# Experts' beginning reordered: packed products of the shared unit between the router's steps, its low halves on GpSimd

### What does this kernel compute?

```python
def ffn(h):                                   # h: layernormed tokens, 2048 x 128
    affinity = sigmoid(h @ router_w)          # 64 experts
    top_scores, top_idx = top_k(affinity, 8)
    top_w = top_scores / (sum(top_scores) + 1e-9)
    router_mask = scatter(top_w, top_idx)     # 2048 x 64, zero where not chosen
    shared = (silu(h @ shared_gate_w) * (h @ shared_up_w)) @ shared_down_w      # 64 wide
    act = silu(h @ expert_gate[e]) * (h @ expert_up[e])                         # 64 wide, for each e
    return shared + sum_e (act * router_mask[:, e]) @ expert_down[e]

x = x + 0.5 * ffn(layernorm(x))
x = x + attention(layernorm(x))
x = x + 0.5 * ffn(layernorm(x))
```

### What was edited?

The shared unit's gate and up weights are loaded side by side as one 128-wide block, so that one triple of products gives gate in rows 0 to 63 and up in rows 64 to 127 of one bank; Silu, product, high, low and down then work on 64 rows. `low` of the shared unit moves from VectorE to GpSimd (`shared_low`), with a semaphore of its own. On TensorE the shared steps 0 and 1 stand ahead of the logits of chunks 2 and 3. On VectorE `choose`, `product` and `add_up` are interleaved. On ScalarE all four Sigmoids stand behind the Silus of steps 0 and 1 and ahead of those of steps 2 and 3. The rest of the diff renumbers semaphore counts.

```diff
@@ SyncE @@
             sp.dma_start(raw[0][:, 0, 0:WIDE], w["sgate"]).then_inc(loaded[0], 16)
-            sp.dma_start(raw[0][:, 1, 0:WIDE], w["sup"]).then_inc(loaded[0], 16)
+            sp.dma_start(raw[0][:, 0, WIDE:2 * WIDE], w["sup"]).then_inc(loaded[0], 16)
@@ GpSimd @@
+            def shared_low(k):
+
+                pool.wait_ge(ahi_done, k + 1)
+                pool.tensor_tensor(alo[k][SHARED, :], act[k % 2][SHARED, :], ahi[k][SHARED, :].bitcast(F32),
+                                   ALU.subtract).then_inc(shared_split, 1)
...
             tokens_low(3)
+            shared_low(0)
             keep(0)
-            for c in range(1, NC):
-                keep(c)
-                divide(c - 1)
-            divide(NC - 1)
+            keep(1)
+            shared_low(1)
+            divide(0)
+            keep(2)
+            divide(1)
+            keep(3)
+            divide(2)
+            divide(3)
+            shared_low(2)
+            shared_low(3)
@@ ScalarE @@
             logits_copied(1)
-            affinity(0)
-            affinity(1)
             transposed(3)
-            logits_copied(2)
-            affinity(2)
-            logits_copied(3)
-            affinity(3)
-            if setup is not None:
-                setup.angle(act_e)
...
             step(0, 0)
+            logits_copied(2)
             step(1, 1)
+            logits_copied(3)
             high(0, 0)
+            for c in range(NC):
+                affinity(c)
+            if setup is not None:
+                setup.angle(act_e)
+            high(1, 1)
             step(2, 2)
-            high(1, 1)
             step(3, 3)
             high(2, 2)
@@ VectorE @@
-            for c in range(NC):
-                choose(c)
-            for c in range(NC):
-                add_up(c)
...
                     if k >= 2:
-                        dve.wait_ge(alo_done, k - 1)
-                    dve.tensor_tensor(act[m % 2][:, :], silu[m % 2][:, :], up_ps[m % 2][:, :], ALU.mult).then_inc(
-                        gated_done, 1)
+                        dve.wait_ge(shared_split, k - 1)
+                    dve.tensor_tensor(act[m % 2][SHARED, :], silu[m % 2][SHARED, :], gate_ps[m % 2][WIDE:2 * WIDE, :],
+                                      ALU.mult).then_inc(gated_done, 1)
...
+            choose(0)
+            choose(1)
             product(0, 0)
-            for k in range(1, 4):
-                product(k, k)
-                low(k - 1, k - 1)
+            choose(2)
+            product(1, 1)
+            choose(3)
+            add_up(0)
+            add_up(1)
+            product(2, 2)
+            add_up(2)
+            product(3, 3)
+            add_up(3)
             for m in range(8):
                 product(4 + m, m)
                 weigh(4 + m, m, 1)
-                low(3 + m, (3 + m) % 8)
+                if m >= 1:
+                    low(3 + m, (3 + m) % 8)
@@ TensorE @@
+                if static and k < 4:
+                    if k >= 2:
+                        pe.wait_ge(gated_done, k - 1)
+                    triple(gate_ps[m % 2][:, :], 0, slot, xhi[:, cs], xlo[:, cs], True, True).then_inc(up_done, 1)
+                    return
...
             logits(0)
-            for c in (2, 3):
-                turn(c)
-                logits(c - 1)
-            logits(NC - 1)
+            turn(2)
+            logits(1)
+            turn(3)
             pe.wait_ge(split_done, 2)
             for c in range(NC):
                 pe.wait_ge(xT_split, c + 1)
                 up_step(0, c, c, c)
+                if c < 2:
+                    logits(c + 2)
             for c in range(NC):
                 weights_turned(c)
```

More of the change, by code:

```diff
@@ L15 @@
 EXPERTS, WIDE, TOPK = 64, 64, 8
+SHARED, ROUTED = slice(0, WIDE), slice(0, 2 * WIDE)
 CHUNK = 512
@@ L166, in ffn_phase @@
         alo_done = sem("alo_done")
+        shared_split = sem("shared_split")
         down_done = sem("down_done")
@@ L359, in step @@
             def step(k, m):
-                act_e.wait_ge(gate_done, k + 1)
+                rows = SHARED if isinstance(k, int) and k < 4 else ROUTED
+                if rows is SHARED:
+                    act_e.wait_ge(up_done, k + 1)
+                else:
+                    act_e.wait_ge(gate_done, k - 3)
                 if not (isinstance(k, int) and k < 2):
                     act_e.wait_ge(gated_done, k - 1)
-                act_e.activation(silu[m % 2][:, :], gate_ps[m % 2][:, :], ACT.Silu).then_inc(silu_done, 1)
+                act_e.activation(silu[m % 2][rows, :], gate_ps[m % 2][rows, :], ACT.Silu).then_inc(silu_done, 1)
             def high(k, m):
@@ L372, in high @@
                     act_e.wait_ge(down_done, k - 3)
-                act_e.activation(ahi[m % 4][:, :], act[m % 2][:, :], ACT.Copy).then_inc(ahi_done, 1)
+                rows = SHARED if isinstance(k, int) and k < 4 else ROUTED
+                act_e.activation(ahi[m % 4][rows, :], act[m % 2][rows, :], ACT.Copy).then_inc(ahi_done, 1)
             step(0, 0)
+            logits_copied(2)
             step(1, 1)
+            logits_copied(3)
             high(0, 0)
+            for c in range(NC):
[3 more added lines that the diff above has]
+            high(1, 1)
             step(2, 2)
-            high(1, 1)
             step(3, 3)
@@ L468, in weigh @@
                 dve.wait_ge(gated_done, k + 1)
-                dve.wait_ge(alo_done, k - 1)
+                if isinstance(k, int) and k < 6:
+                    dve.wait_ge(shared_split, k - 1)
+                else:
+                    dve.wait_ge(alo_done, k - 5)
                 dve.tensor_tensor(act[m % 2][:, :], gated[m % 2][:, :], mask[slot][:, c * CHUNK:(c + 1) * CHUNK],
@@ L532, in first_mask, with triple @@
                 last.then_inc(mask_ps, 1)
[L534 to L537, removed]
+            def triple(out, i, slot, hi, lo, first, last, rows=slice(0, 128)):
+                pe.matmul(out, whi[slot][rows, i, :], hi[rows, :], start=first, stop=False)
+                pe.matmul(out, whi[slot][rows, i, :], lo[rows, :], start=False, stop=False)
+                return pe.matmul(out, wlo[slot][rows, i, :], hi[rows, :], start=False, stop=last)
             def up_step(slot, c, k, m):
@@ L541, in up_step @@
                 static = isinstance(k, int)
-                if not (static and k < 2):
+                if static and k < 4:
[3 more added lines that the diff above has]
+                    return
+                if static and k < 6:
+                    pe.wait_ge(gated_done, k - 1)
+                else:
                     pe.wait_ge(silu_done, k - 1)
                 triple(gate_ps[m % 2][:, :], 0, slot, xhi[:, cs], xlo[:, cs], True, True).then_inc(gate_done, 1)
-                if not (static and k < 2):
+                if not (static and k < 6):
                     pe.wait_ge(gated_done, k - 1)
@@ L551, in down_step @@
                     pe.wait_ge(split_done, split)
-                pe.wait_ge(alo_done, k + 1)
-                done = triple(acc[c][:, :], 2, slot, ahi[m % 4][:, :], alo[m % 4][:, :], first, last)
+                if first:
+                    pe.wait_ge(shared_split, k + 1)
+                else:
+                    pe.wait_ge(alo_done, k - 3)
+                rows = SHARED if first else ROUTED
+                done = triple(acc[c][:, :], 2, slot, ahi[m % 4][:, :], alo[m % 4][:, :], first, last, rows)
                 done.then_inc(down_done, 1)
```

### Where does the old version spend its time?

One profiled execution on the slowest core, in us unless ns is written; L12 is line 12 of the kernel. 1 busy time (PEld: TensorE's weight loads), 2 busy tenths in 40 slices (PEclk: granted clock), 3 DMA queues, 4 the chain that ended last, 5 costly groups with the idle time before them and its releaser, 6 DMA issues. The chain is left out here.

```text
span 1149.7 us, 26606 instructions
## 1 busy us (share of the span) xinstructions
PE 1075.0 (94%) x8594; PEld 882.4 (77%) x8594; DVE 977.9 (85%) x1896; ACT 686.1 (60%) x1773; POOL 579.1 (50%) x953
## 2 busy tenths in 40 slices
PE   5899999999877989999999999999869999999998
PEld 4788888888654678787887878887757888888886
DVE  7799999999877897998989898753186999999997
ACT  5555555555555675746666766777755555555554
POOL 4233434333127777976667788788442233332321
PEclk9999999999977899999999999999969999999999
DMA  2567676777502101010111111210005777767773
GB/s 59 106 143 157 138 160 139 155 148 148 109 24 68 41 20 60 23 43 23 42 42 37 34 33 42 60 43 7 1 19 106 153 151 148 152 141 157 138 160 86
DMA packets 83161, 101.09 MB, mean 88 GB/s; under 512 B 57281, under 2 KB 70785, under 8 KB 75137
## 3 DMA queue, kind: packets, MB, share of 16 engines
q1 hardware_dynamic: 82016, 99.41, 39.6%
q10 hardware_dynamic: 1056, 0.52, 0.2%
HBM read 97.40 MB, written 2.51 MB: 87 GB/s over the span
## 5 line engine op out<-in xcount | busy, mean ns | idle before, releaser
L364 ACT ACTIVATE silu_f<-bank 128x512 f32<-128x512 f32 x264 | 158.0, 598 | 242.8 <-PE bank L537 242.6
L254 POOL CAST whi_f<-raw_f 128x256 fp32r<-128x256 f32 (+1 forms) x132 | 80.2, 608 | 360.8 <-issue 264.3
L535 PE MATMUL bank<-xhi_f,whi_f 128*128 128x512 f32 x528 | 209.9, 397 | 6.5 <-DVE act_f L455 5.2
L537 PE MATMUL bank<-xhi_f,wlo_f 128*128 128x512 f32 x528 | 209.5, 397 | 0.0
L536 PE MATMUL bank<-xlo_f,whi_f 128*128 128x512 f32 x528 | 208.3, 395 | 0.0
L470 DVE TENSOR_TENSOR act_f<-gated_f,mask_f 128x512 f32<-128x512 f32 x256 | 184.4, 720 | 17.6 <-DVE gated_f L458 5.9
L475 DVE TENSOR_TENSOR alo_f<-act_f,ahi_f 128x512 fp32r<-128x512 f32 x264 | 195.2, 739 | 0.4
L458 DVE TENSOR_TENSOR gated_f<-silu_f,bank 128x512 f32<-128x512 f32 x256 | 174.7, 682 | 16.2 <-PE bank L537 11.9
L373 ACT ACTIVATE ahi_f<-act_f 128x512 fp32r<-128x512 f32 x264 | 165.1, 625 | 12.9 <-DVE act_f L455 6.6
L1391 PE MATMUL bank<-ctab,hot 128*128 128x128 f16 x2048 | 127.8, 220 | 9.4 <-DVE G L1292 7.9
L916 POOL TENSOR_TENSOR tmp<-G,trig 128x128 f32<-128x128 f32 x240 | 132.2, 580 | 4.1 <-DVE G L1292 3.9
(11 more groups left out here) (189 smaller groups left out, 1961.0 us busy)
## 6 DMA issues: line engine op xcount, KB each, us to landing
mask_f<-mask_dram_f SPq DMA_DIRECT2D x124, 512.0 KB, 5.8
idxb<-idx_dram SPq DMA_DIRECT2D x30, 512.0 KB, 3.8
raw_f<-n_ffn_expert_gate_k_dram SPq DMA_DIRECT2D x64, 64.0 KB, 5.9
raw_f<-in_ffn_expert_up_k_dram SPq DMA_DIRECT2D x64, 64.0 KB, 5.7
raw_f<-n_ffn_expert_down_k_dram SPq DMA_DIRECT2D x64, 64.0 KB, 5.3
cwin<-cpad SPq DMA_DIRECT2D x80, 16.0 KB, 2.1
mask_dram_f<-weightT_f SPq DMA_DIRECT2D x4, 256.0 KB, 3.0
out_dram<-xs SPq DMA_DIRECT2D x4, 256.0 KB, 2.7
```

Source lines behind the costliest of these rows:

```text
L364: act_e.activation(silu[m % 2][:, :], gate_ps[m % 2][:, :], ACT.Silu).then_inc(silu_done, 1)
L535: pe.matmul(out, whi[slot][:, i, :], hi, start=first, stop=False)
L537: return pe.matmul(out, wlo[slot][:, i, :], hi, start=False, stop=last)
```

### How fast was the old version?

| what | value |
|---|---|
| median of 3 runs | 1152.0 us |
| the profiled execution | 1151.6 us, its span 1149.7 us |
| mean granted TensorE clock | 0.972 |
| TensorE busy | 1075.0 us, 94% |
| VectorE busy | 977.9 us, 85% |
| ScalarE busy | 686.1 us, 60% |
| GpSimd busy | 579.1 us, 50% |

### What did the forecast say?

The prediction took the router's path up to the first mask, which starts the pair loop, as the bound of each stage's beginning. Order (0 to +1 us per stage) and clock (about 1) gave 1152.0 + about 3 = 1155.0 us, range 1151.0 to 1160.0.

### What happened to the run time?

About level: a run takes 0.45% more time than it did.

The changed kernel takes 1156.91 us (median of 20 runs, 1154.31 to 1161.74) against 1151.85 us (20 runs, 1149.2 to 1154.67): a ratio of 1.0045, 95% interval 1.0036 to 1.0055. It is slower by 5.06 us.

The account below looks back on a forecast made before the run.

Parts of the forecast that it names:

- That the loop is untouched and only the shift of its start counts: Pair loop of each expert stage: code unchanged, so only the shift of its start (41.35 us before) counts, twice.
- That the router's order brings the last division near 35 to 36 us and shifts the loop by 0 to +1 us per stage: Router before the loop: last division later than 31.55 us, turned weights near 35.5 to 36.5, saving spent, shift 0 to +1.
- That TensorE stands nearly idle and drops its clock, for about 1 us more in each stage, less in the second: TensorE idle about 27 to 35 us; next expert step and part of the 3.71 us mask slow, about 1 us more.
- The strongest way to the other side: Last division about 33 us, clock holds, each loop about 2 us earlier: 1148 us; faster by over 0.3% given 0.10.
- The sum: Whole kernel: 1152.0 us plus about 3 from both stages' router order and lower clock, giving 1155 us.

### Why was the prediction right in its direction, and which terms of its sum missed?

The forecast was 1155.0 us, range 1151 to 1160, with a chance of 0.43 for slower by over 0.3% and 0.47 for within 0.3%; measured were 1156.9 us, slower by 0.45% (0.36 to 0.55). **The main cause of the loss is TensorE: it stands idle for the router and then turns the weights and makes the first mask at its lower clock, and its shared down products, now on 64 rows, each time break the overlap of weight loads with products.** Filling the idle time with idle products alone took the changed kernel from 1156.9 to 1152.8 us; putting the down products back on 128 rows alone took it to 1154.9; both together to 1150.1 us, 1.8 below the kernel before (ratio 0.9988, 0.9977 to 0.9999).

Times "into the stage" below count from the stage's first layernorm statistic. Steps are numbered from 0; the Silu of step 5 is the first one behind the mask and marks the start of the loop.

- *That the loop is untouched and only the shift of its start counts.* This step failed. The loop's code is the same, but the shared down products stand among its first steps, and their row count changed. From the Silu of step 5 to that of step 9 the first stage took 9.71 us before and 10.86 after, the second 9.74 and 10.87: 2.3 us that the sum did not have. The kernel before with nothing but 64-row down products showed the same 10.86 and 10.88 us and took 1155.2 us against 1152.0. At full clock the starts of two neighbouring products lie 0.23 us apart, with 64 rows as with 128, so fewer rows saved nothing; at each change of row count two of these distances are 0.32 and 0.33 us, which is 0.19 us more, and there are six changes a stage. The Trainium skill, "TensorEngine Tiling (Array Packing)", Tiling Modes, Key Properties, has that changing the tiling mode drains TensorE. If products on 64 and on 128 rows count as two such modes, which no run here tells, the trace agrees: the next weights are not loaded ahead there.
- *That the router's order brings the last division near 35 to 36 us and shifts the loop by 0 to +1 us per stage.* Too dark. The last division ended at 33.91 us (33.30 plus 0.61), and the expert step behind the last turned weights started 0.6 us earlier into the first stage than before (30.05 instead of 30.66 us). In the second stage that point came 1.57 us earlier, 1.08 of it because the kernel before had paid 2.99 us for its turned weights there instead of 1.91.
- *That TensorE stands nearly idle and drops its clock, for about 1 us more in each stage, less in the second.* The mechanism was right. TensorE's last shared product started at 25.79 us, the first turned weights came at 29.72 after 3.53 us of idle, and the granted clock was 0.50 from there to 34.6 us. The size was off in the first stage: the stretch from the expert step behind the turned weights to the loop grew from 5.97 to 7.95 us, by 2.0 and not by 1, and with TensorE kept busy the Silu of step 5 came 2.40 us earlier. In the second stage it grew by 0.71 us. With idle products in both, 4.1 us came back in the median, where the forecast had priced the clock at less than 2; in the traces 1.3 us of it lay in attention, which was not touched.
- *The strongest way to the other side: the last division near 33 us, the clock holds, each loop starts about 2 us earlier, 1148 us.* The clock did not hold. Where it was made to hold and the rows were put back, the kernel was faster than before, but by 1.8 us, not 4. In that kernel, at the full clock, the Silu of step 5 came at 37.43 and 37.23 us, where the old order had 37.63 in the first stage and, where the clock was up, 37.57 in the second. With idle products and still 64 rows the first stage had it at 36.60 us, 1.0 us early: there the last two comparisons on VectorE took 0.29 and 0.53 us, while with 128 rows and idle products they met GpSimd's low halves and took 1.28 and 1.22.
- *The sum.* The forecast had 0 to +1 from the order and about +1 from the clock per stage, +3 in all. In the traces the beginnings gave +1.37 and -0.85, the row changes +1.15 and +1.13, and attention +2.06, 5.3 us with small remainders. So the beginnings, which were to give all of the 3 us, gave 0.5, and that the forecast lies only 1.9 us off is in part luck: what it left out made up for what it counted too high. Attention's part is not shown to be the change's doing: the same instructions took 519.1 to 524.8 us in eight executions, and the old kernel with its first loop 2.6 us later lost 1.6 us (0.2 to 2.8). The old second stage differs between executions as well: in two of them its Silu of step 5 came at 39.17 and 39.19 us, after turned weights at the lower clock, and in two others at 37.57 and 37.55. Held against the early two, the change costs the second stage about 1.9 us (38.32 less 37.57, plus 1.13), against the late two 0.3; with 2.77 in the first stage that makes 3.0 to 4.7 of the median's 5.06. This is an estimate from single executions, not a measurement; the rest stays open.

### What carries over to other kernels?

An order that lets TensorE finish early leaves it idle later: look at what TensorE does right after the new gap, and price that work at 1.2 GHz (here 2.84 us for an expert step that takes 1.57 at the full clock), or fill the gap with idle products. Before cutting a product to fewer rows to "save" work, look at its neighbours: alternating 64-row and 128-row products cost 0.19 us a change and saved nothing; keep one shape, or put all products of one shape together. And cut the span at fixed marks before explaining a difference: two of the 5.3 us lay in a part that the change did not touch.

### What did the runs show of the hardware that was not expected?

- A change between 64 and 128 rows costs TensorE 0.19 us here (fp32r, 512 columns, full clock), in both directions: the weight load comes 0.54 us after the one before it instead of 0.23, and the loader is idle for 0.36 us of that.
- A tiny VectorE operation can wait for a whole GpSimd one. In the changed kernel's timeline the 128x4 addition at line 458, 0.17 us at its shortest, lasts until two GpSimd operations have ended (29.69 and 29.66 us), also the one that started after it:

```profile
27.84 1.26 POOL L294 TENSOR_TENSOR alo_f<-act_f,ahi_f 64x512 fp32r<-64x512 f32 x1
...
28.33 1.36 DVE L458 TENSOR_SCALAR wsum_f<-wsum_f 128x4 f32<-128x4 f32 x1
29.06 0.60 POOL L287 TENSOR_TENSOR weight_f<-aff_f,wsum_f 128x256 f32<-128x256 f32 x1
```

  In the changed kernel with its down products on 128 rows and idle products put in, the comparison at line 452, 0.29 us at its shortest, falls into the first low half on GpSimd instead:

```profile
24.33 1.26 POOL L296 TENSOR_TENSOR alo_f<-act_f,ahi_f 128x512 fp32r<-128x512 f32 x1 [2.67 <-ACT ahi_f L386]
24.46 1.28 DVE L452 TENSOR_SCALAR rep_f<-rep_f 128x256 f32<-128x256 f32 x1
```

  and again into the second (27.81 us, 1.22 us long). There VectorE's sums come later, and the last group of turned weights starts 30.07 us into the stage instead of 29.24 with idle products alone. In the changed kernel the same comparison had ended at 24.50 us and the low half began at 24.57, so 0.07 us kept them apart. The Trainium skill, "SBUF — State Buffer", Who interferes with whom, says that such an operation and GpSimd can want the same pair of ports and that the one issued later waits for the whole of the other. By that rule, the trace agrees where GpSimd started first; that the addition also waited for a GpSimd operation that started 0.73 us after it is only what the trace shows. So moving work to GpSimd isn't free for VectorE even where its own queue is empty.
- 64 rows take as long as 128 on ScalarE (Silu 0.59 and 0.60 us), on VectorE (product 0.69 us either way) and on GpSimd (low half 1.26 or 1.27 us either way).
- The time of one kernel's executions goes with the mean clock that they are granted: of the 20 of the changed kernel the longest, 1161.74 us, had a mean of 0.957, and the two at 0.970 took 1155.56 and 1154.54 us.
